# Weights asked for later, one slot fewer, bf16 rank sums, narrow output transposes and moved early scores in a Mamba, attention and expert kernel

**Profiler page.** The page is one execution under the profiler, slowest core; times in us unless marked ns, Lnnn a source line. Parts: engine busy times, 40 slices in busy tenths (PEclk is TensorE's granted clock), DMA queues, the critical chain, the costliest instruction groups (busy, mean ns, idle before and its releaser), DMA issues.

```text
span 851.2 us, 16435 instructions
## 1 busy us (share of the span) xinstructions
PE 757.1 (89%) x4489; PEld 378.7 (44%) x4490; DVE 597.2 (70%) x1212; ACT 474.3 (56%) x862; POOL 220.8 (26%) x329
## 2 busy tenths in 40 slices
PE   6699999999876799999999999999999997249992
PEld 6245654556534123333333333333333432249992
DVE  1376777888766678888887888868888861416772
ACT  1311454443513478777776877768777776125550
POOL 0024332444212200202203112122031221306674
PEclk9986999999956699999999999999999999569997
DMA  5232244334531432122221213222131430177760
GB/s 167 97 96 86 63 149 129 120 96 148 180 96 62 115 83 65 31 73 63 67 62 56 72 37 91 52 64 62 41 96 32 123 87 26 54 186 218 245 212 28
DMA packets 52637, 81.52 MB, mean 96 GB/s; under 512 B 10632, under 2 KB 32520, under 8 KB 51560
## 3 DMA queue, kind: packets, MB, share of 16 engines
q1 hardware_dynamic: 45880, 67.14, 27.8%
q10 hardware_dynamic: 3888, 6.95, 2.7%
q0 software_dynamic: 2816, 6.84, 2.4%
HBM read 57.28 MB, written 19.55 MB: 90 GB/s over the span
## 4 chain that ended last, share of the span: by engine, by line
PE 56%; DVE 4%; issue 2%; DMA 2%; ACT 1%; POOL 1%; POOLq 0%; SPq 0%; ACTq 0%; DVEq 0%
PE pv_ps L1070 14%; PE t_ps L1059 14%; PE s_ps L1050 12%; PE s_ps L1599 4%; PE t_ps L1609 4%; DVE neg_max L1254 2%; PE misc L1086 2%; PE misc L1098 1%; DMA scratch_rows<-row_cur,dest 1%; PE misc L1078 1%; PE misc L1110 1%; ACT p_t L1195 1%; PE s_ps L1591 1%; PE misc L1092 0%; PE misc L1104 0%
## 5 line engine op out<-in xcount | busy, mean ns | idle before, releaser
L1195 ACT ACTIVATE p_t<-t_ps 128x512 f32<-128x512 f32 x512 | 294.6, 595 | 105.0 <-PE t_ps L1059 88.3
L1254 DVE TENSOR_REDUCE neg_max<-s_ps 128x2 f32<-128x1024 f32 x244 | 293.1, 1222 | 70.8 <-PE s_ps L1050 68.2
L1059 PE MATMUL t_ps<-q_st,k_st 84*128 84x512 bf16 x512 | 197.3, 388 | 6.2 <-ACT p_t L1195 4.1
L1050 PE MATMUL s_ps<-k_st,q_st 72*128 72x512 bf16 x488 | 149.4, 388 | 3.3 <-PEq L39 1.9
L1070 PE MATMUL pv_ps<-p_t,v_st 128*32 128x512 f32 x1024 | 139.0, 615 | 1.3 <-ACT p_t L1195 1.0
L1059 PEld LDWEIGHTS t_ps<-q_st,k_st 84*128 84x128 bf16 x512 | 50.0, 99 | 172.1 <-ACT p_t L1195 136.6
L1420 POOL TENSOR_TENSOR max_part<-neg_max,zero 128x16 bf16<-128x16 f32 x31 | 7.6, 244 | 303.9 <-DVE neg_max L1254 303.9
L1050 PEld LDWEIGHTS s_ps<-k_st,q_st 72*128 72x128 bf16 x488 | 46.3, 99 | 38.1 <-DVE neg_max L1254 8.6
L339 PE MATMUL bank_a<-xt,w_tap 128*128 (+4 forms) x128 | 61.9, 640 | 0.0
L521 ACT ACTIVATE x_conv<-bank_a,conv_b 128x512 f32<-128x512 f32 x16 | 11.0, 687 | 76.1 <-PE bank_a L339 76.1
L649 DVE TENSOR_TENSOR_SCAN seg<-decay_bc,ident 128x512 f32<-128x512 f32 x32 | 46.5, 1497 | 0.0
(11 more groups left out here) (195 smaller groups left out, 1034.5 us busy)
## 6 DMA issues: line engine op xcount, KB each, us to landing
q_st<-scratch_q SPq DMA_DIRECT2D x90, 96.0 KB
k_st<-scratch_k SPq DMA_DIRECT2D x90, 96.0 KB
decay_bc<-scratch_decay SPq DMA_DIRECT2D x8, 1024.0 KB, 5.4
q_st<-scratch_rows SPq DMA_DIRECT2D x40, 128.5 KB, 2.5
scratch_q<-part SPq DMA_DIRECT2D x40, 128.0 KB, 1.7
k_st<-in_w ACTq DMA_DIRECT2D x20, 256.0 KB, 2.8
k_st<-in_w SPq DMA_DIRECT2D x20, 256.0 KB, 3.2
cum_bc<-scratch_cum SPq DMA_DIRECT2D x16, 256.0 KB, 6.5
```

Of the source, the lines that this page charges most:

```text
L1050: mm = pe.matmul(s_ps[u][:, j % 2], q_st[p][g][0:KS, i, j * P:(j + 1) * P], k_st[p][g][0:KS, i], start=True, stop=True)
L1059: pe.matmul(t_ps[i % 2][:], k_st[p][g][0:KM, i, m * P:(m + 1) * P], q_st[p][g][0:KM, i], start=True, stop=True).then_inc(st_mm, 1)
L1195: act.activation(p_t[:, (HG * m + i) % NPT], t_ps[i % 2][:], ACT.Exp, scale=SCALE).then_inc(exp_done, 1)
L1254: v.tensor_reduce(neg_max[:, g % 2, 2 * u:2 * u + 2, i], s_ps[u][:], AX_X, ALU.max, negate=True).then_inc(s_max, 1)
```

**Old kernel.**

| what | value |
|---|---|
| median of three runs | 853.57 us |
| profiled execution, its span | 853.0 us, 851.2 us |
| TensorE (PE) busy | 757.1 us, 89% |
| VectorE (DVE) busy | 597.2 us, 70% |
| ScalarE (ACT) busy | 474.3 us, 56% |
| GpSimd (POOL) busy | 220.8 us, 26% |
| first and last output transposes | 310.1 us, 720.2 us |
| first row of a slot asked for | 753.03 us |
| last slot's down matmul ends | 834.3 us |
| PE idle before the transposed scores (512 of them) | 6.2 us, 4.1 us of it until ScalarE's exponentials |

**Computes.**

```python
x = layernorm(x + (mamba2(x) + x))
def ffn(x):
    x = x + msa(ln1(x))                   # softmax(q k^T / sqrt(8)) v, then w_proj
    xf = ln2(x)
    one_hot = eye(E)[argmax(xf @ gate_w + gate_b)]
    h = gelu(einsum('td,edh->teh', xf, w1))
    return x + einsum('te,ted->td', one_hot, einsum('teh,ehd->ted', h, w2))
out = layernorm(x + ffn(x))
```

**Change tried.** The kernel gets 39 slots instead of 40; the pipeline's loop and its remainder, and the last slot's norm, are made to fit an odd number. Of the first eight `w1` loads, two (slots 0 and 1) stay where they were; 3, 5 and 7 are asked for by ScalarE's queue after the scatters and clears have landed, and 2, 4 and 6 by SyncE's queue behind the first rows. The output transposes become plain f32 matmuls with 36 columns of the identity (nine per head) as the moving operand. The operands of the rank sums become bf16. The early scores 2 to 5 leave the output matmuls of the last Mamba batch, and the later ones keep their order and stand at other places.

```diff
-NSLOT = NT + E
+NSLOT = NT + E - 1
...
             def behind_turn(n):
-                early_scores(*((1, 2), (14, 17))[n])
+                early_scores(*((1, 2), (12, 15))[n])
...
-                    early_scores(6, 7)
+                    early_scores(2, 3)
...
-                    early_scores(20, N_EARLY)
+                    early_scores(18, N_EARLY)
...
-                    early_scores(9, 14)
+                    early_scores(5, 12)
...
                     for c in range(J):
-                        if isinstance(b, int) and b == B - 1 and q == 0:
-                            early_scores(2 + c, 3 + c)
...
-                    early_scores(7, 9)
+                    early_scores(3, 5)
...
-                    early_scores(17, 19)
+                    early_scores(15, 17)
...
-                        early_scores(19, 20)
+                        early_scores(17, 18)
...
-                    early_maxima(0, 6)
+                    early_maxima(0, 2)
...
-                    early_maxima(6, 8)
+                    early_maxima(2, 4)
...
-                    early_maxima(8, 9)
+                    early_maxima(4, 5)
...
-                early_maxima(*((9, 20), (20, N_EARLY))[n])
+                early_maxima(*((5, 18), (18, N_EARLY))[n])
...
-        one_hot = sb("one_hot", [P, E, J])
+        one_hot = sb("one_hot", [P, E, J], BF16)
         go_on = sb("go_on", [P, E, J])
-        so_far = sb("so_far", [P, E, J])
-        ones_sq = sb("ones_sq", [P, P])
+        so_far = sb("so_far", [P, E, J], BF16)
+        ones_sq = sb("ones_sq", [P, P], BF16)
+        tri_bf = sb("tri_bf", [P, P], BF16)
...
                 for j in range(J):
-                    mm = pe.transpose(misc[:, j * P:(j + 1) * P], o_t[:, j * P:(j + 1) * P], ident[:, 0:P])
+                    mm = pe.matmul(misc[:, j * HG * (DK + 1):(j + 1) * HG * (DK + 1)].rearrange("p (i c) -> p i c", i=HG),
+                                   o_t[:, j * P:(j + 1) * P],
+                                   ident[:, 0:P].rearrange("p (i x) -> p i x", i=HG)[:, :, 0:DK + 1], start=True, stop=True)
                 mm.then_inc(ot_tr, 1)
...
-                pe.matmul(misc[:, 0:J * E], route["tri_less"][:], one_hot[:].rearrange("p e j -> p j e"), start=True, stop=False)
+                pe.matmul(misc[:, 0:J * E], tri_bf[:], one_hot[:].rearrange("p e j -> p j e"), start=True, stop=False)
...
-                o = misc[:].rearrange("p (j i c) -> p j i c", j=J, i=HG)
+                o = misc[:, 0:J * HG * (DK + 1)].rearrange("p (j i c) -> p j i c", j=J, i=HG)
...
-        for k in range(NSLOT, NSLOT + last):
+        for k in range(NSLOT // U * U, NSLOT + last):
             step(k, k // U, k % U)
...
-        for k in range(0, U, 2):
-            load_w1(k)
+        load_w1(0)
...
-            if k >= U and k % 2 == 0:
+            if k and k % 2 == 0:
                 load_w1(k)
...
         for k in range(1, U, 2):
+            if k == 3:
+                act.wait_ge(zero_in, 16 * (1 + E))
+                act.wait_ge(rows_out, 16 * J * B)
             e = act.value_load(expert[0:1, k:k + 1], min_val=0, max_val=E - 1)
...
-            if u % 2:
-                w = u % 4 - 1
+            if u % 2 or isinstance(k, int) and k == NSLOT - 1:
+                w = u % 4 // 2 * 2
```

More of the change, by code:

```diff
@@ L1365, in body @@
                         v.memset(go_on[:, :, 0:1], 0.0).then_inc(set_dve, 1)
-                        v.wait_ge(set_dve, 3)
+                        v.tensor_copy(tri_bf[:], route["tri_less"][:]).then_inc(set_dve, 1)
+                        v.wait_ge(set_dve, 4)
                     for m in range(J):
@@ L1710, in pool_slots @@
         for u in range(U):
-            pool.wait_ge(fin_out[u], 16 * (NSLOT // U))
+            pool.wait_ge(fin_out[u], 16 * ((NSLOT - u + U - 1) // U))
     return {"sp": sync_slots, "pe": tensor_slots, "act": scalar_slots, "v": vector_slots, "pool": pool_slots}
```

**After the run.** New time over old: 1.0062, so slower.

The changed kernel takes 859.9 us (median of 20 runs, 854.67 to 863.11) where the kernel before takes 853.96 us (20 runs, 851.6 to 857.18). The ratio is 1.0062, 95% interval 1.0047 to 1.0077: slower, by about 5.3 us (the medians lie 5.9 us apart). One run of the repetition further down, 872.21 us at a lower granted clock (0.884 in the mean against 0.92 to 0.93), counts in its median but not in its ratio. The profiled execution took 854.89 us (span 853.1 us) and is among the quickest; a second profile, of an execution of 858.17 us, is used where the two differ.

The account below looks back on a forecast made before the run. TensorE was taken to set the pace from 290 to 720 us and in the expert slots, transfers between. +12 - 3 - 1.9 - 4 - 2 = about +1 us gave 855 us, range 848 to 861.

Parts of the forecast that it names:

- Twice the passes for the output transposes, +12 us: Attention's output transposes: four passes a group become eight, 0.44 to about 0.89 us, over 32 groups; 12 us counted.
- Fewer columns don't help: Output transposes: eight passes with one moving column still took 0.97 us of weight loads, about 0.11 us apart.
- Of the 14 us that the passes add to TensorE, 2 us fill its gaps: Output transposes: 14 us of TensorE time, a little filling gaps left by waits on ScalarE, so 12 us counted.
- Rank sums with bf16 operands, -3 us: Rank sums: six f32 passes become three bf16 passes, about 0.4 us in each of eight batches, 3 us gained.
- One expert slot less, -1.9 us: Expert slots, where TensorE sets the pace at 1.90 us a slot: one fewer gains 1.9 us.
- The slots' rows 4 us earlier, with six of eight weight loads out of the scatters' way: Border to expert slots: last scatter's 8.16 us wait falls to about 4 us; later six weights still arrive in time.
- Four early scores leave the last Mamba batch's output matmuls, and 2 us stay gained: Last Mamba batch: four early scores, 0.61 us each, are done later beside other waits; about 2 us stay gained.

Follow-up runs that it names:

- the repetition further down: The changed kernel run again with no edit, on another chip: 859.46 us (10 runs), ratio 1.0063 to the kernel before.

**Why the prediction had the direction and the main cost right, and its sum too small.**

The prediction was 855 us, slightly slower; the changed kernel took 859.9 us against 853.96 us. The main cause is the output transposes: as plain f32 matmuls they take 256 passes instead of 128, which costs 12 to 14 us by the medians with them put in or taken out alone, and the gains of the other edits win back only part of that. The reasons of the prediction, one by one:

- **Twice the passes for the output transposes, +12 us: right.** With the transposes put back alone, the changed kernel fell from 859.46 to 845.64 us; with the narrow matmuls alone, the kernel before rose from 854.79 to 866.85 us. In the traces the stretch from the first to the last output transpose grew by 12.7 us and 11.6 us in these two pairs. The trace of the kernel before has 128 matmul records and 128 weight loads for the 128 transposes, that of the changed kernel 256 and 256 for the f32 matmuls in their place; the four of a group, as one block, went from 0.60 to 0.98 us.
- **Fewer columns don't help: right.** Eight passes of 36 columns took 0.98 us, and eight of 8 columns (the gate) took 0.95 us. In these blocks the weight loads of 128 columns are 0.11 us apart (median), and so are those of the transposes, which move 128 columns. Not every pass keeps that distance: the bf16 passes of the rank sums, which also load 128 columns, start 0.03 us apart.
- **Of the 14 us that the passes add to TensorE, 2 us fill its gaps: right sum, wrong reason.** The quarter of one group that holds the output transposes went from 3.28 to 3.66 us, and the block itself grew by as much, 0.38 us. There no gap took any of it; the block grew by 0.06 us less than the 0.44 us counted for each group.
- **Rank sums with bf16 operands, -3 us: right in kind, too small.** This was counted as 0.4 us for each batch. One batch's three sums went from 0.73 to 0.23 us, as the bf16 passes are half as many and start 0.03 us apart. Between kernels that differ in the attention loop by this alone, the stretch from the first to the last output transpose shrank by 4.0 us (421.7 to 417.7) and 5.1 us (410.1 to 405.0). Seven batches lie in it, so 0.5 us each explains 3.5 us; what the rest is stays open. It wasn't run alone.
- **One expert slot less, -1.9 us: right by the trace.** A slot takes 1.89 us, and there are 39 instead of 40. It wasn't run alone.
- **The slots' rows 4 us earlier, with six of eight weight loads out of the scatters' way: the step that failed.** The last scatter's wait was to fall from 8.16 to about 4 us; it fell to 6.5 to 7.1 us in the four traces with the loads moved, against 7.4 to 8.4 us in the four without. The row loads are asked for only 1.6 to 1.9 us sooner behind the last scatter in the pairs compared, and three of the moved loads then run beside the first rows: slot 1's rows come 1.70 and 2.67 us behind slot 0's work in two profiles, where the two slots were turned together before. With the weight loads put back the kernel took 860.22 us beside 859.46: nothing gained. The first rows had been priced as if they would still land alone, with the weights moved into just that time.
- **Four early scores leave the last Mamba batch's output matmuls, and 2 us stay gained: failed too.** Moving them alone gave 854.75 us beside 853.81, ratio 1.0022 (0.9994 to 1.0051). The output matmuls did get shorter, 7.0 to 8.3 us in six traces against 9.4 and 10.2 us, but the stretch from the next output projection to the first score of attention got longer, 28.1 to 28.7 us against 26.4 and 27.0 us: the scores done later are not free there. And when attention began early, TensorE ran in it at the lower clock for longer: the three traces that reached it within 41.4 us of the first early score show a granted clock of 0.50 from 295 to 300 us and took 28.2 or 28.3 us from the first score to the first output transpose, the five others 0.61 to 1.00 and 25.4 to 26.0 us.

With the measured sizes the sum comes out: 12 us more, 4 to 5 us less for the ranks and 1.2 us less for the last batch's (from its first rank matmul to VectorE's next step 1.46 us before, 0.27 after), 1.9 us less for the slot, nothing for the weights and the early scores. That is +4 to +5 us, and the ratio says +5.3 us (4.0 to 6.6). The predicted +1 us was too low because it counted 6 us for the two gains that failed; the ranks, which gave 2 to 3 us more than their 3 us, made up for part of that. That the time still lies within the range (848 to 861 us) is thus partly luck: without that error the other way it would have been 862 to 863 us. The sizes also fit a second pair: with the transposes put back and all else kept, the kernel was 8.7 us quicker than the kernel before by the ratio (5.8 to 11.7), and the sum without its 12 us gives 7 to 8 us.

**What to carry to other kernels.**

Count the matmul records in a trace, not the columns: four f32 matmuls against a part of the identity moved 36 columns each instead of 128, and still came to eight records with eight weight loads where four transposes had four, 0.98 us instead of 0.60. With bf16 operands, which here hold small whole numbers, the rank sums of a batch went from six records in 0.73 us to three in 0.23. A transfer moved out of one transfer's way can stand in the way of the next (slot 1's transpose waited 1.70 and 2.67 us on its rows with three weight loads beside them, and 1.12 us without): look at what lands in the time it is moved to. Microseconds saved ahead of a busy stage can be lost inside it: the three traces in which attention began 40.9 to 41.4 us behind the first early score needed 28.2 or 28.3 us more to the first output transpose, at a granted clock of 0.50 from 295 to 300 us, and the five in which it began 42.5 to 44.6 us behind it needed 25.4 to 26.0 us, at 0.61 to 1.00. So time the stage's end and not its start.

**What the runs showed that was not expected.**

The changed kernel's 20 executions spread over 8.4 us (854.67 to 863.11), those of the kernel before over 5.6 us (851.6 to 857.18). Two later sets of the kernel before spread as widely, 851.92 to 859.25 and 848.9 to 856.94 us, so the spread isn't shown to come from the change. Two profiles of it, 3.3 us apart, have attention of the same length (418.5 and 417.7 us from the first to the last output transpose). They part ahead of it, at two places. The slower one starts the first batch's Mamba states 2.5 us earlier than the quick one (55.50 against 57.96 us) and the second batch's 2.4 us later (85.52 against 83.15); from 70 to 80 us its granted clock is 0.55, and 0.92 in the quick one. It loses another 2.2 us in the projections behind the last Mamba batch's output matmuls, where the granted clock is 1.00 in one and 0.50 in the other. The quick one, in the timeline:

```profile
249.42 1.16 PE L482 MATMUL bank_t<-w_qkv,xln_t 128*128 128x128 f32 x8
...
250.41 1.88 PE L493 MATMUL bank_a<-xln_t,w_qkv 128*128 128x512 f32 x4
```

The slower one, the same instructions:

```profile
251.96 2.07 PE L482 MATMUL bank_t<-w_qkv,xln_t 128*128 128x128 f32 x8
...
253.83 3.20 PE L493 MATMUL bank_a<-xln_t,w_qkv 128*128 128x512 f32 x4
```

The same program pays 1.16 or 2.07 us, and 1.88 or 3.20 us, for the same work. From 250 to 255 us the granted clock is 1.00 in the quick one and 0.50 in the other. Ahead of that, from 230 to 240 us, TensorE is busy for 2.5 us in the quick one and 3.2 us in the slower one, at a granted clock of 0.60 and 0.63; from 240 to 250 us it is busy for 10.0 and 8.6 us, at 0.55 and 0.50. From 300 to 700 us, in the attention loop, the clock is 0.99 in the mean in the first profile of the kernel before and 1.00 in that of the changed kernel. What sets the time at which it rises was not shown; whether the clock explains the whole spread was not tried.
